# Three residual layers on eight cores: bias placed in the accumulation banks, a third weight area, masks spread over the groups

## The edit

- Bias: for slabs 1 to 7 ScalarE writes it into the PSUM bank (`fill_bank`) and TensorE accumulates on it without a start flag; only slab 0 keeps an addition to R by GpSimd.
- The normalized pieces are written in place into xnT and transposed from there; the split between ScalarE and GpSimd changes.
- A third ring area shares its space with the mask buffers and four of the six staging buffers of layer 1. Groups 0 to 2 use all three, then layer 0 alternates between two (group 31 goes to the third), layer 2 rotates over three and prepares two groups ahead.
- Masks: four buffers, loaded by the SP queue, four or three of them in each of 18 groups.
- Zeros are converted by the DMA itself, issued by GpSimd into a single buffer.
- VectorE multiplies the next chunk before it adds zeros to the last one. At a boundary the weights are prepared ahead and the steps of the statistics of two blocks are interleaved.

```diff
+def ring_slot(G):
+    if G < 3:
+        return G
+    if G < 63:
+        return 2 if G == 31 else (1 - G % 2 if G < 31 else G % 2)
+    return 2 if G == 63 else (1, 0, 2)[(G - 64) % 3]
 def w_slot(i):
-    return i % 3 if i < 16 else (i - 16) % 6
+    return (i - 16) % 6 if 16 <= i < 240 else i % 2
-def by_act(l, k):
-    return k < (2 if l else 1)
+def by_act(l, t, k):
+    return k < 1 if l else t == 7 and k < 2
+def masks_with(G):
+    at = [k for k in range(5, 28) if k % 4]
+    if G not in at:
+        return 0, 0
+    n = at.index(G)
+    first = 4 * n if n < 10 else 40 + 3 * (n - 10)
+    return first, first + (4 if n < 10 else 3)
...
+        def fill_bank(l, s, t):
+            sc.wait_ge(s_b, 16 * (8 * l + s + 1))
+            sc.wait_ge(v_ev, 8 * (8 * l + s - 1) + t + 1)
+            sc.activation(ps[t][:], bias_sb[:], AF.Identity).then_inc(a_pf, 1)
...
+        def load_zeros(l, s):
+            if l or s:
+                g.wait_ge(v_w, 16 * slab_no(l, s))
+            if l == 2 and s == 0:
+                g.wait_ge(v_wm, WTILES)
+            g.dma_start(out=Z4[:], in_=bass.AP(zd, 512 * s, [[D, 32], [0, 4], [1, 512]])).then_inc(s_Z, 16)
...
+                    g.tensor_scalar(piece(t, k), Rap(t, 1024 * k, 1024), istd[:, t:t + 1],
+                                    nmi[:, t:t + 1], ALU.mult, ALU.add).then_inc(g_xn, 1)
...
+        def group_of_ffn(G, now):
+            stat = earlier_stats(now)
+            masks = list(range(*masks_with(G))) if G < 32 else []
+            for c in range(4):
+                times_scale(G, c)
+                if c < len(stat):
+                    slab_stats(*stat[c])
+                if c:
+                    plus_zero(G, c - 1)
+                if c >= 2 and masks:
+                    sum_mask(masks.pop(0))
+            plus_zero(G, 3)
+            for m in masks:
+                sum_mask(m)
+        def last_of_slab(G, now):
+            l, s = now // 32, now // 4 % 8
+            for t in range(4):
+                accumulate(l, s, t)
+                times_scale(G, t)
+                if t:
+                    plus_zero(G, t - 1)
+            plus_zero(G, 3)
+            for t in range(4, NB):
+                accumulate(l, s, t)
+        def boundary(l):
+            def bn(t):
+                return 64 * (l + 1) + 56 + t + 1
+            accumulate(l, 7, 0)
+            slab_stats(l + 1, 7, 0)
+            aggregate(l + 1, 0, bn(0))
+            eps_and_neg(l + 1, 0)
+            reciprocal(l + 1, 0)
+            accumulate(l, 7, 1)
+            slab_stats(l + 1, 7, 1)
+            for t in range(2, NB):
+                accumulate(l, 7, t)
+                aggregate(l + 1, t - 1, bn(t - 1))
+                eps_and_neg(l + 1, t - 1)
+                slab_stats(l + 1, 7, t)
+                reciprocal(l + 1, t - 1)
+                if t == 5:
+                    copy_transposed(l + 1, 0)
...
+        for i in range(8):
+            mask_tile(i)
+        boundary(0)
...
+        for i in range(243, 256):
+            mask_tile(i)
...
+        dequantize(64)
+        boundary(1)
...
-            if g == 0 and G:
-                te.wait_ge(v_ev, 8 * (8 * l + s - 1) + t + 1)
+            if g == 0 and s:
+                te.wait_ge(a_pf, 56 * l + 8 * (s - 1) + t + 1)
...
-                                ring[G % 2][:, 512 * kk:512 * (kk + 1)],
-                                start=(k == 0), stop=(k == 31))
+                                ring[ring_slot(G)][:, 512 * kk:512 * (kk + 1)],
+                                start=(k == 0 and s == 0), stop=(k == 31), skip_group_check=True)
...
-                    block(G, t, (l + 1, t - 6) if G % 32 == 31 and t >= 6 and l < 2 else None)
+                    tr = {5: 0, 7: 1}.get(t) if G % 32 == 31 and l < 2 else None
+                    block(G, t, None if tr is None else (l + 1, tr))
```

More of the change, by code:

```diff
@@ L26, with ring_before, q_uses @@
 WTILES = 256
+def ring_slot(G):
[4 more added lines that the diff above has]
+    return 2 if G == 63 else (1, 0, 2)[(G - 64) % 3]
+def ring_before(G):
+    return max([k for k in range(G) if ring_slot(k) == ring_slot(G)], default=-1)
+DQ_ORDER = ([(G, c) for G in range(30) for c in range(4)] + [(31, 0), (31, 1)]
+            + [(30, c) for c in range(4)] + [(31, 2), (31, 3)]
+            + [(G, c) for G in range(64, NGRP) for c in range(4)])
+DQ_NO = {chunk: n + 1 for n, chunk in enumerate(DQ_ORDER)}
+def q_uses(G, c):
+    return len([1 for k, d in DQ_ORDER[:DQ_NO[G, c]] if d == c and ring_slot(k) == ring_slot(G)])
 def w_slot(i):
-    return i % 3 if i < 16 else (i - 16) % 6
+    return (i - 16) % 6 if 16 <= i < 240 else i % 2
 def w_uses(i):
@@ L115, in build_nc @@
     stU.close()
[L116 to L120, removed]
+    wst = [E(nc.sbuf_tensor(f"wst{i}", [128, 512], F32)) for i in range(2)]
+    stC = ExitStack()
+    ring.append(stC.enter_context(nc.sbuf_tensor("ring2", [128, 4096], BF16)))
+    stC.close()
     stM = ExitStack()
-    mk = [stM.enter_context(nc.sbuf_tensor(f"mk{i}", [128, 512], I32)) for i in range(3)]
+    mk = [stM.enter_context(nc.sbuf_tensor(f"mk{i}", [128, 512], I32)) for i in range(4)]
     stM.close()
-    wst += [E(nc.sbuf_tensor(f"wst{i}", [128, 512], F32)) for i in range(3, 6)]
+    wst += [E(nc.sbuf_tensor(f"wst{i}", [128, 512], F32)) for i in range(2, 6)]
     ps = [E(nc.psum_tensor(f"ps{t}", [128, 512], F32)) for t in range(NB)]
@@ L129, in sem @@
         return E(nc.semaphore(name))
+    s_id = sem("idn_in")
     s_x = [[sem(f"x_in{t}_{h}") for h in range(2)] for t in range(NB)]
-    s_q = [[sem(f"q_in{r}_{c}") for c in range(4)] for r in range(2)]
+    s_q = [[sem(f"q_in{r}_{c}") for c in range(4)] for r in range(3)]
     s_S = sem("S_in")
-    s_zf = sem("zf_in")
+    s_Z = sem("Z_in")
     s_b = sem("bias_in")
-    s_m = [sem(f"mask_in{i}") for i in range(3)]
+    s_m = [sem(f"mask_in{i}") for i in range(4)]
     s_wt = [sem(f"wt_in{i}") for i in range(6)]
-    s_id = sem("idn_in")
     s_y = sem("y_out")
@@ L211, in load_scales, with load_q, load_mask @@
             sy.dma_start(out=S4[:], in_=bass.AP(sd, 512 * s, [[D, 32], [0, 4], [1, 512]])).then_inc(s_S, 16)
[L213 to L223, removed]
-                sy.dma_start(out=chunk(G, c).bitcast(I16),
-                             in_=qd[4 * (G % 32) + c]).then_inc(s_q[G % 2][c], 16)
+        def load_q(G, c0, c1):
+            for c in range(c0, c1):
+                if ring_before(G) >= 0:
+                    sy.wait_ge(p_free, 4 * ring_before(G) + c + 1)
+                if G == 31:
+                    sy.wait_ge(v_mr, NMASK)
+                sy.dma_start(out=chunk(G, c).bitcast(I16),
+                             in_=qd[4 * (G % 32) + c]).then_inc(s_q[ring_slot(G)][c], 16)
+        def load_mask(m):
+            if m >= 4:
+                sy.wait_ge(v_mr, m - 3)
+            else:
+                sy.wait_ge(p_free, 12)
+            sy.dma_start(out=mk[m % 4][:], in_=md[:, 512 * m:512 * (m + 1)]).then_inc(s_m[m % 4], 16)
         def load_wt(G):
             for i in range(8 * (G - 32), 8 * (G - 32) + 8):
-                if i < 3:
+                if w_before(i) >= 0:
+                    sy.wait_ge(v_wm, w_before(i) + 1)
+                elif w_slot(i) >= 2:
+                    sy.wait_ge(p_free, 4 * 32)
+                else:
                     sy.wait_ge(v_w, 4 * 32)
                     sy.wait_ge(v_bm, 1)
[L232 to L235, removed]
                 sy.dma_start(out=wst[w_slot(i)][:], in_=wd[i]).then_inc(s_wt[w_slot(i)], 16)
[L238 to L244, removed]
         def load_x(t):
@@ L249, in load_x @@
                              in_=x_in[128 * t:128 * (t + 1), 2048 * h:2048 * (h + 1)]).then_inc(s_x[t][h], 16)
+        load_q(0, 0, 1)
+        load_scales(0, 0)
+        load_q(0, 1, 4)
+        load_x(0)
         sy.dma_start(out=idn_sb[:], in_=idn).then_inc(s_id, 16)
[L252 to L256, removed]
+        load_q(1, 0, 4)
         for t in range(1, NB):
             load_x(t)
[L259 to L274, removed]
+        load_q(2, 0, 4)
+        for G in range(3, 30):
+            if G % 4 == 0:
+                load_scales(0, G // 4)
+            load_q(G, 0, 4)
+            for m in range(*masks_with(G)):
+                load_mask(m)
+        load_q(31, 0, 2)
+        load_q(30, 0, 4)
+        load_q(31, 2, 4)
+        for G in range(32, 64):
+            load_wt(G)
+        for G in range(64, NGRP):
+            if G % 4 == 0:
+                load_scales(2, G // 4 % 8)
+            load_q(G, 0, 4)
     def scalar_program(sc):
@@ L287, in normalize @@
             sc.wait_ge(a_nmi, n)
[L288 to L291, removed]
             for k in range(4):
[L293 to L299, removed]
+                if by_act(l, t, k):
+                    sc.activation(piece(t, k), Rap(t, 1024 * k, 1024), AF.Identity,
+                                  scale=istd[:, t:t + 1], bias=nmi[:, t:t + 1]).then_inc(a_xn, 1)
         def copy_transposed(l, t):
```

(154 more changed lines are left out.)

191 lines of the change are left out of this document (68 added, 123 removed).

## What the kernel has to compute

```python
x = x + 0.5 * ffn(layernorm(x))        # ffn: w = q * scale + zero (per 128 inputs), x @ w.T + bias
x = x + attn(layernorm(x))             # attn: w = weight * (32x32 block has any mask set), x @ w.T + bias
x = x + 0.5 * ffn(layernorm(x))        # the same ffn weights again
# x: 8192 x 4096 float32; every w: 4096 x 4096; layernorm over the 4096, eps 1e-5, no affine
```

## The kernel as it stood

| | |
|---|---|
| time, median of 3 (lowest, highest) | 1538.37 us (1531.5, 1593.42) |
| profiled execution: its own time, its span | 1537.55 us, 1536.0 us |
| TensorE matmul busy | 1402.1 us, 91% of the span |
| VectorE, GpSimd, ScalarE busy | 988.7, 477.1, 125.5 us |
| TensorE busy from 0 to 96 us | 51.9 us |
| TensorE busy from 800 to 1000 us (layer 1), granted clock | 199.05 us, 1.00 |
| TensorE busy from 200 to 300 us (layer 0), granted clock | 90.45 us, 0.93 |
| TensorE busy from 1300 to 1480 us (layer 2), granted clock | 179.16 us, 1.00 |
| chain that ended last, by engine | PE 71%, DVE 12%, DMA 7%, issue 6% |

### Profiler output for the unedited kernel

One profiled execution on the slowest core, in us unless ns is written; L12 is line 12 of the kernel. 1 busy time (PEld: TensorE's weight loads), 2 busy tenths in 40 slices (PEclk: granted clock), 3 DMA queues, 4 the chain that ended last, 5 costly groups with the idle time before them and its releaser, 6 DMA issues.

```text
span 1536.0 us, 20722 instructions; the slowest of 8 cores (1512.8 to 1536.0 us)
## 1 busy us (share of the span) xinstructions
PE 1402.1 (91%) x6775; PEld 651.2 (42%) x6912; DVE 988.7 (64%) x1349; ACT 125.5 (8%) x165; POOL 477.1 (31%) x476
## 2 busy tenths in 40 slices
PE   1769978989899886999999999996899999999999
PEld 1434433434334334444444444443544444444444
DVE  6957586777876876465465456447585775666664
ACT  1710000000000016100000000004500000000000
POOL 1562243223422314321121211212452422424332
PEclk9979989999999998999999999998999999999999
DMA  9724425234334232455455555451043343443342
GB/s 279 238 80 129 120 74 161 86 122 142 99 128 127 90 118 65 134 172 162 138 183 149 161 168 152 135 144 61 32 147 98 128 153 110 134 141 107 124 151 83
DMA packets 106233, 200.64 MB, mean 131 GB/s; under 512 B 11920, under 2 KB 18064, under 8 KB 104080
## 3 DMA queue, kind: packets, MB, share of 16 engines
q1 hardware_dynamic: 87696, 165.75, 35.2%
q10 hardware_dynamic: 18432, 33.56, 6.5%
HBM read 182.48 MB, written 16.78 MB: 130 GB/s over the span
## 4 chain that ended last, share of the span: by engine, by line
PE 71%; DVE 12%; DMA 7%; issue 6%; ACT 1%; POOL 1%; DVEq 1%; SPq 0%; ACTq 0%; POOLq 0%
PE ps L562 69%; DVE ring L395 6%; DMA mk<-md 4%; DMA ring<-qd 3%; PE ps L543 2%; DVE stats L439 2%; DVE R L429 1%; ACT xnT L306 1%; DVE ring L400 1%; DVE bmsum L455 1%; DMA bias_sb<-fb 1%; POOL xnp L364 0%; DMA wst<-wd 0%; ACT xnp L298 0%; DVE xnT L472 0%
## 5 line engine op out<-in xcount | busy, mean ns | idle before, releaser
L562 PE MATMUL ps<-ring,xnT 128*128 128x512 bf16 x6007 | 1353.8, 383 | 53.2 <-DVE ring L400 43.9
L562 PEld LDWEIGHTS ps<-ring,xnT 128*128 128x128 bf16 x6144 | 600.3, 99 | 774.6 <-issue 82.5
L377 POOL TENSOR_TENSOR R<-bias_sb,R 128x256 f32<-128x256 f32 x384 | 368.9, 995 | 314.8 <-DMA bias_sb<-ab 309.6
L395 DVE TENSOR_TENSOR ring<-ring,S 128x1024 bf16<-128x1024 int16 x256 | 324.8, 1269 | 125.8 <-DMA ring<-qd 125.7
L412 DVE TENSOR_TENSOR ring<-wst,bm 128x512 bf16<-128x512 f32 x256 | 167.3, 705 | 103.7 <-PE ps L562 89.7
L400 DVE TENSOR_TENSOR ring<-ring,Z 128x1024 bf16<-128x1024 bf16 x256 | 201.4, 787 | 46.4 <-DVE ring L395 46.4
L370 POOL TENSOR_SCALAR bias_sb<-bias_sb 128x256 f32<-128x256 f32 x32 | 34.7, 1083 | 551.0 <-DMA bias_sb<-fb 551.0
L543 PE MATMUL ps<-idn_sb,xnp 128*128 128x128 bf16 x768 | 64.6, 236 | 77.4 <-ACT xnp L298 34.7
L439 DVE BATCH_NORM_STATS2 stats<-R 128x6 f32<-128x512 f32 x192 | 126.6, 684 | 1.6
L364 POOL TENSOR_SCALAR xnp<-R,istd,nmi 128x1024 bf16<-128x1024 f32 x56 | 73.4, 1317 | 162.2 <-ACT nmi L285 92.6
L429 DVE SCALAR_TENSOR_TENSOR R<-ps,R 128x512 f32<-128x512 f32 x128 | 83.8, 680 | 56.0 <-PE ps L562 56.0
(11 more groups left out here) (8 smaller groups left out, 9.3 us busy)
## 6 DMA issues: line engine op xcount, KB each, us to landing
ring<-qd SPq DMA_DIRECT2D x256, 256.0 KB, 4.1
wst<-wd SPq DMA_DIRECT2D x256, 256.0 KB, 4.0
R<-x_in SPq DMA_DIRECT2D x16, 1024.0 KB, 27.2
mk<-md ACTq DMA_DIRECT2D x64, 256.0 KB, 5.6
y<-R ACTq DMA_DIRECT2D x64, 256.0 KB, 3.2
S<-sd SPq DMA_DIRECT2D x16, 256.0 KB, 4.7
zf<-zd SPq DMA_DIRECT2D x16, 256.0 KB, 6.0
bias_sb<-fb SPq DMA_DIRECT2D x32, 128.0 KB, 4.6
```

Source lines behind the costliest of these rows:

```text
L377: g.tensor_tensor(r, bias_sb[:], r, ALU.add).then_inc(g_b, 1)
L395: v.tensor_tensor(w.rearrange("p (a b) -> p a b", a=2), w.bitcast(I16).rearrange("p (a b) -> p a b", a=2), bass.AP(S4, 0, [[512, 128], [0, ...
L562: ins = te.matmul(ps[t][:], xnT[:, t * D + 128 * k:t * D + 128 * (k + 1)], ring[G % 2][:, 512 * kk:512 * (kk + 1)], start=(k == 0), stop=( ...
```

## Forecast, written ahead of the run

The prediction took TensorE as the bound, with gains only where it waits: 1538 - 33 (layer 0) - 10 (boundaries) = 1495 us, range 1470 to 1525 us.

## Measured

New time over old: 0.9553, so faster.

The change made the kernel faster by 4.5%: the ratio of the times is 0.9553, 95% interval 0.9507 to 0.9599. Executions took 1466.1, 1468.1 and 1469.2 us, against 1531.5 to 1539.6 us before, so about 69 us were gained.

The account below looks back on a forecast made before the run.

Parts of the forecast that it names:

- The main cause: Layer 0, 96 to 520 us: masks landing in time end VectorE's 62.7 us idle, returning about 33 of TensorE's 41.1 us.
- The margin: Layer 0: VectorE needs 12.9 us of work per TensorE group of about 13.9 us, a thin margin of 1 us.
- The term of the boundaries: Two layer boundaries: of TensorE's waits of 18.9 + 7.0 + 5.0 us behind VectorE, 10 us come back.
- The bias adds: They leave GpSimd, which is off the path; the sum has no term for them.
- The rival: Staging buffers and late zeros stall TensorE about 15 us per boundary, 3 us per slab change: 1545 us; no own chance.

## Review

### Why the prediction was right, and by how much it fell short

The prediction was faster, 1495 us in a range of 1470 to 1525 us, with 33 us from layer 0 and 10 us from the boundaries. The time was 1466 to 1469 us: the direction and the main mechanism were right, the gain of 69 us was larger than the 43 us forecast, and the times lie at the very end of the range, 1 to 4 us below it.

**The main cause was named rightly: VectorE waited in line for masks.** The forecast was that the 62.7 us in which VectorE stood idle before mask sums in layer 0 delayed the weights, and that an early, even supply of masks would return 33 of the 41.1 us that TensorE waited there. In the trace after, VectorE waits 1.1 us for masks and TensorE 5.2 us for weights: 36 us came back. With nothing but the masks' schedule changed in the kernel before, the time was 1489 to 1502 us, a ratio of 0.9737 (0.9675 to 0.9799): that alone is 59% of the gain, some 40 us. Loading only three masks while all sums stayed gave the same within the intervals, 0.9767, so it was the waiting and not the summing. Putting the old kind of mask schedule back into the new kernel cost 22 us (give or take 14), all of it in layer 0. From the fifth group of layer 0 to its last but one, TensorE's matmuls took 402.3 to 420.8 us on the 8 cores before, 373.0 to 379.0 us in the new kernel and 373.0 to 375.9 us in the old one with only the masks rescheduled. On the slowest cores this stretch became 41.8 us shorter, somewhat more than the waits that went: TensorE's granted clock rose there too, from 0.95 to 1.00 between 96 and 500 us, which the sum did not count.

**The margin was there, and wider than reckoned.** The prediction gave VectorE 12.9 us of work for a group of 13.9 us and called this thin. After the change its idle time in layer 0 before the products is 60.9 us in some 27 groups, 2.3 us for each. Its products and sums had become shorter (1215 and 678 ns instead of 1251 and 777), 0.5 us in a group of four chunks.

**The term of the boundaries was too small: 10 us, where they gave 26.** The prediction counted 10 us back, of 31 us of waits there. From the last group of a layer to the fourth of the next, the slowest core took 107.8 and 109.9 us before and 89.5 and 102.4 us after. The cause is VectorE's order there, with the weights prepared ahead: with the old order put back into the new kernel the time was 1490 to 1501 us, 27 us slower (give or take 11), and the two stretches took 109.8 and 109.2 us again. Two things were left out of the sum. The waits that went were nearer 18 us than 10: about 36 us in all stood around the two boundaries before (500 to 620 and 1000 to 1110 us, without 4 us of waits for weights), and about 18 us stand there after. And TensorE's clock was not counted at all: with the old order in the new kernel, behind waits of 5 to 6 us, its granted clock was 0.83 in the stretch from 500 to 560 us, where the new kernel has 1.00 at the same place. Where the new kernel still waits, 8.6 us at the second boundary, its transposes run at half speed behind it too (0.85 us for eight, later 0.44).

**The start was left out of the sum.** TensorE's first matmul comes 4.1 us later, but its first four groups take 88.5 us instead of 99.7, which is 7.1 us in the balance. Without the pipelined dequantization these groups took 94.9 us on the slowest core; what brings the rest was not tried.

**The bias adds were priced at nothing. For the gain that held, but they are not free.** The reason given was that GpSimd, with 369 us of bias adds, is off the path. In layer 0 of the old kernel with only the masks rescheduled the additions were still there, and TensorE's matmuls took no longer than in the new kernel, as said above; layer 2 took 386.6 us before and after. Yet with additions on GpSimd put back into the new kernel, in another form (192 of 512 columns instead of 384 of 256), the time was 1481 to 1495 us, 19 us slower (give or take 13). Beside them VectorE's products took 1335 instead of 1215 ns and its sums 818 instead of 678, while the mask sums and the statistics, with one input each, stayed at 675 and 684 ns. The Trainium skill, page "SBUF — State Buffer", section "Who interferes with whom", says that a VectorE instruction with two SBUF inputs contends with a GpSimd instruction that reads SBUF, and that one with at most one SBUF input does not, outside VectorE's 2-port modes; these traces agree, and add the price of 120 to 140 ns per operation on average. VectorE's idle time before the products of layer 0 fell from 60.9 to 38.2 us, and TensorE waited 15.4 us for weights and 7.9 us for accumulations. So the additions use up VectorE's margin; in the old kernel with the masks rescheduled that did not reach TensorE, in the new one it did. Which difference between the two makes this so was not tried.

**The rival did not come about, save for a rest.** It was feared that the zeros, now in a single buffer, would stall each change of slab: VectorE's idle time before the sums with zeros is 0.0 us in layer 0, and no wait of VectorE for zeros stands in the trace. It was feared that two staging buffers would hold up the boundaries by 15 us each: at the second boundary the loads of the last staged tiles, and of the next layer's first weights, do stand in the chain, and one wait of 8.6 us for the first normalized piece is the largest left there. From the chain of work that ended last in the kernel after, 960 to 1000 us:

```profile
962.79 2.61 DMA wst<-wd
965.50 0.70 DVE ring L441
966.26 3.41 DMA wst<-wd
969.76 0.70 DVE ring L441
...
971.18 6.28 DMA ring<-qd
```

**Pipelining the dequantization was a side matter.** It means that VectorE multiplies the next chunk before it adds the zeros to the last one. Without it the new kernel took 1476 to 1481 us, 14 us slower (give or take 10), but TensorE's waits for weights stayed at 6.1 us. On the slowest core the first four groups took 6.4 us longer and the two boundaries 5.4 us; layer 0 behind its start was no longer (378.0 us against 379.0). What a third weight area does by itself was not tried.

The parts undone one by one add up to 22 + 27 + 19 + 14 = 82 us against the 69 gained; with 10 to 14 us of uncertainty on each, that excess is not clear of noise. Three of them, the masks, the additions and the pipelining, take time of the same engine, VectorE, so it would be no surprise if one covered for another, but no run undid two at once.

### What to carry to other kernels

An engine that works in program order passes every late load on to all that stands behind it: look not only at how busy it is, but at which wait stands in front of work that the bottleneck needs, and put early and evenly what can be loaded early. Before an engine off the path is called free, compare the durations of its neighbour's operations in stretches with and without it; whether longer operations cost time depends on the margin that is left. To see where a gain lies, compare the same stretch of the bottleneck's instructions in both kernels, on all cores. And a stop of the matrix engine costs more than its own length, because the clock behind it may be lower: count both.

### What the runs showed of the hardware that was not expected

- Additions on GpSimd lengthened VectorE's operations with two inputs in SBUF by 10% (1215 to 1335 ns) and 21% (678 to 818 ns), and those with one input not at all (676 and 675 ns; 684 and 684 ns).
- A wait of TensorE of 8.6 us at a boundary was followed by some 3.5 us at the lower clock level (eight transposes in 0.85 us), and then by the upper one (0.44 us). Of two waits of 3.5 us in the same trace, the one at the second boundary was followed by the lower level, the one at the first was not. With waits of 5.1 and 6.2 us in a stretch of 60 us its clock was 0.83 on average, and 1.00 in the kernel that had only one wait of 3.5 us there.
- With late masks the cores of one execution differ more: from the fifth group of layer 0 to its last but one, TensorE's matmuls took 402.3 to 420.8 us in the kernel before and 385.1 to 404.5 us in the new kernel with the old mask schedule, but 373.0 to 379.0 us in the new kernel and 373.0 to 373.4 us in the old one with three mask loads. TensorE's waits for weights there were 9.6 us on the best core with late masks and 21.9 us on the slowest. The time is that of the slowest core, so such a spread counts in full.
